# Two-layer graph network, 8 units a core: heads halved by column part, a last unit in halves, square roots on ScalarE, new orders

## Chip, cores and metric

One Trainium2 chip, all 8 of its cores. Each core works on its own 8 batch items ("units", 0 to 7) with all the weights; the cores exchange nothing. The metric is the device time of the slowest core in microseconds (us); lower is better.

## The reference

x is (64, 128, 256) in float32, so a core has 8 units of 128 rows by 256 columns. Two layers, each behind a layer norm and a ReLU:

```
h = relu(layernorm(x))
# layer 0: graph attention, one head, over all 128 nodes
hw = h @ W;  s1 = hw . a1;  s2 = hw . a2
e = leaky_relu(s1[i] + s2[j]) * adj
x = x + elu(softmax(e) @ hw + beta * hw)
h = relu(layernorm(x))
# layer 1: attention with 8 heads of 32 columns, masked by adj
q, k, v = split(h @ w_qkv)
p = softmax(where(adj == 0, -inf, q k^T / sqrt(32)))     # per head
o = concat(p v) @ w_proj + b_proj
x = x + o + layernorm(o) * ln_gamma + ln_beta
```

## The kernel before

Every engine has its instruction list written out by hand, as calls of small functions named for one step of one unit (u) or of a pair of units (g = u // 2). Steps on different engines are tied by semaphores, and each function waits for "the n-th time" that a step was done; tables such as `MAXIMA`, `P_TURNS` or `AVS` say which place a unit has in its engine's list, so they repeat the order of the calls. Nothing is scheduled at run time: an engine that waits holds everything behind it in its list.

Layer 0 of a unit: VectorE takes mean and variance (`layer_stats`, `layer_moments`), VectorE or GpSimd subtracts the mean (`centred`, L943 and L1303), TensorE transposes (`z_turn`), ScalarE applies the ReLU (`h_copy`), TensorE multiplies by W (`gat_product`, L367), ScalarE copies with the row's factor (`hw_copy`), then come the leaky scores (`leaky`), their mask and maximum (`e0_masked`), the exponential (`p0_exp`), its scaling by the sum (`p0_scale`, on ScalarE or GpSimd), a transpose (`p0_turn`), the product (`att0`, L397) and the elu on ScalarE and VectorE.

Layer 1: h is split in a high and a low part (`h_high` on ScalarE, `h_low` on VectorE, L956), and each of the 12 products for q, k and v of a pair is 12 matmuls (`three_products`, L320). `scores(u)` (L447) writes the 8 heads into PSUM banks 0 to 3, two heads a bank: head c*4+j lies in bank j at column part c. `maxima(u, s)` (VectorE, L1016) masks four heads and takes their row minimum, `p_exp(u, s)` (ScalarE, L776) exponentiates the same four, `half_inverse` and `p_norm` (GpSimd, L1323) scale them, `p_turn(u, s)` (TensorE, L458) transposes them, `p_t_copy(u, s)` (ScalarE L784 or VectorE L1024) brings them back from PSUM. A half s is heads {2s, 2s+1, 4+2s, 5+2s}, that is, two banks with both column parts; `at` says where a head lies in the tile p. `av(u)` (L475) needs both halves and makes both column parts c of o_t, which `proj(u)` (L491 for the bias, L497) multiplies by w_proj, one matmul a part.

For units 6 and 7 there is no `p_norm`: the inverse sums are spread over the head's columns (`inverse`, `inv_spread`), transposed (`inv_turn`), copied (`inv_copy`, L1047 on VectorE, L792 on ScalarE) and multiplied into the attention output by `normalise` (VectorE, L1055).

The end of a unit: `layer_stats(2, u)` (L931), `layer_moments`, `centre` (L1060) and `residual` (L1067) on VectorE, `add_eps` (L1285) and `inverse_std` (a power of -0.5, L1298) on GpSimd, then `scale_y` and `add_residual` on GpSimd, or for unit 7 `result` (VectorE, L1074), and a store by DMA. `keep_warm` (L503) is dummy work for TensorE in the first 17 us.

```
for s in range(HALF):            # av(u) waits for both halves
    ...
for c in range(C):
    for j in range(HC):
        hh = c * HC + j
        mm = pe.matmul(bk[AV_BANK[u]][j * HD:(j + 1) * HD, c * N:(c + 1) * N],
                       v[g][:, b, hh * HD:(hh + 1) * HD], p_t[u % NP][:, j * C + c, :], ...)
```

## Time and profile before

| what | value |
| --- | --- |
| median of 3 runs | 80.23 us (79.80 to 80.48) |
| the profiled execution, its own time | 79.97 us |
| its span on the slowest core | 78.2 us (cores: 77.2 to 78.2) |
| what lies around the span | 1.8 us |
| TensorE, VectorE, ScalarE, GpSimd busy | 91%, 81%, 71%, 69% of the span |

The profile shows one execution on its slowest core. PE is TensorE, PEld its weight loads, DVE is VectorE, ACT is ScalarE, POOL is GpSimd, SP is SyncE. A matmul's row overlaps the next one's (its end is modelled), so the steps of TensorE are best measured from start to start, as the chain of waits lists them. ScalarE's and VectorE's rows overlap by about a tenth of a microsecond in the same way.

### The profile page before, as it was taken

The page shows a single profiled execution, that of the slowest core. Times are in us where ns is not written, and L with a number is a line of the kernel's source. Part 1 is how long each engine was busy: PE and PEld are TensorE (multiplying, and loading weights), DVE is VectorE, ACT ScalarE, POOL GpSimd, SP SyncE. Part 2 cuts the span into 40 slices and gives each one's busy share as a digit, 9 for nine tenths or more (in the row PEclk, how much of TensorE's full clock was granted, in tenths as well). Part 3 has the DMA queues.
Part 4 walks back from the last instruction along what each step waited for, and adds up shares of the span by engine and source line. Part 5 has one row for each costly group of instructions (what it writes and reads, how often), then busy time and mean ns, then how long its engine had stood idle before and what let it go on. Part 6 is the DMA issues. An engine that isn't in the chain of part 4 may idle for free.

```text
span 78.2 us, 2070 instructions; the slowest of 8 cores (77.2 to 78.2 us)
## 1 busy us (share of the span) xinstructions
PE 71.1 (91%) x637; PEld 56.7 (73%) x637; DVE 62.9 (81%) x299; ACT 55.9 (71%) x217; POOL 53.8 (69%) x99
## 2 busy tenths in 40 slices
PE   3999999999979999999999999999999999998600
PEld 1355886878656896989989988689888779955400
DVE  3083496659979899999999989999879899986670
ACT  0325239999989987499999997999922999952000
POOL 5253049770799768959967799656999598937850
PEclk9999999999999999999999999999999999999975
DMA  0999933441000000000000000000001101120111
GB/s 0 259 203 230 283 132 126 64 66 26 4 0 0 0 0 0 0 0 13 0 0 0 4 0 0 8 0 0 4 8 67 68 1 67 67 73 6 67 67 67
DMA packets 3525, 3.87 MB, mean 50 GB/s; under 512 B 310, under 2 KB 3258, under 8 KB 3514
## 3 DMA queue, kind: packets, MB, share of 16 engines
q1 hardware_dynamic: 2676, 3.02, 14.4%
q10 hardware_dynamic: 838, 0.72, 3.0%
q8 instruction: 5, 0.08, 0.4%
q14 instruction: 6, 0.05, 0.2%
HBM read 2.69 MB, written 1.05 MB: 48 GB/s over the span
## 4 chain that ended last, share of the span: by engine, by line
PE 72%; ACT 13%; DVE 4%; issue 3%; POOL 3%; POOLq 1%; ACTq 0%
PE bank L320 21%; PE bank L503 8%; ACT p L776 7%; PE bank L458 7%; PE score L447 6%; PE bank L367 6%; PE bank L497 4%; PE bank L397 4%; PE bank L361 4%; PE bank L475 3%; ACT p L744 2%; PE bank L338 1%; ACT p_t L784 1%; PE bank L491 1%; PE bank L386 1%
## 5 line engine op out<-in xcount | busy, mean ns | idle before, releaser
L776 ACT ACTIVATE p<-masked,neg_max 128x128 f32<-128x128 f32 x64 | 24.9, 398 | 1.4 <-DVE neg_max L1016 1.4
L1323 POOL TENSOR_TENSOR p<-p,inv_sum 128x512 f32<-128x512 f32 x12 | 12.6, 1050 | 4.1 <-DVE inv_sum L1030 4.1
L1016 DVE CUSTOM_DVE_ANT_0 masked<-score,mask_add 128x128 f32<-128x128 f32 x64 | 14.3, 287 | 0.2 <-PE score L447 0.2
L776 ACT ACTIVATION_READ_ACCUMULATOR p<-masked,neg_max 128x1 f32 x64 | 12.6, 197 | 0.0
L1298 POOL TENSOR_TENSOR rstd<-var_eps,minus_half 128x1 f32<-128x1 f32 (+1 forms) x18 | 11.0, 608 | 0.9
L1285 POOL TENSOR_TENSOR var_eps<-moments,eps 128x1 f32<-128x1 f32 (+1 forms) x18 | 4.2, 231 | 9.3 <-DVE moments L937 8.9
L320 PE MATMUL bank<-h_hi,wq_lo 128*128 128x256 f32 x32 | 9.6, 301 | 0.1
L320 PE MATMUL bank<-h_lo,wq_hi 128*128 128x256 f32 x32 | 9.0, 281 | 0.0
L320 PE MATMUL bank<-h_hi,wq_hi 128*128 128x256 f32 x32 | 9.0, 281 | 0.0
L458 PE MATMUL bank<-ident,p 128*128 128x128 f32 x60 | 8.4, 274 | 0.0
L497 PE MATMUL bank<-wp,inv_t 128*128 128x256 f32 x32 | 8.2, 379 | 0.0
L503 PE MATMUL bank<-warm 128*128 128x512 bf16 x16 | 6.6, 538 | 1.2 <-DVE warm L1077 1.2
L458 PEld LDWEIGHTS bank<-ident,p 128*128 128x128 f32 x60 | 6.8, 141 | 0.5 <-issue 0.2
L367 PE MATMUL bank<-wx,h 128*128 128x258 f32 x28 | 7.0, 380 | 0.0
L320 PEld LDWEIGHTS bank<-h_hi,wq_lo 128*128 128x128 f32 x32 | 6.0, 189 | 0.7 <-issue 0.5
L320 PEld LDWEIGHTS bank<-h_lo,wq_hi 128*128 128x128 f32 x32 | 6.1, 190 | 0.0
L784 ACT ACTIVATE p_t<-bank 128x512 f32<-128x512 f32 x10 | 5.6, 591 | 0.7 <-PE bank L458 0.6
L320 PEld LDWEIGHTS bank<-h_hi,wq_hi 128*128 128x128 f32 x32 | 6.1, 189 | 0.0
L447 PE MATMUL score<-k,q 32*128 32x128 f32 x128 | 5.8, 296 | 0.0
L497 PEld LDWEIGHTS bank<-wp,inv_t 128*128 128x128 f32 x32 | 5.5, 190 | 0.4
L367 PEld LDWEIGHTS bank<-wx,h 128*128 128x128 f32 x28 | 5.2, 190 | 0.8
L447 PEld LDWEIGHTS score<-k,q 32*128 32x128 f32 x128 | 4.3, 185 | 1.6 <-issue 1.0
(130 smaller groups left out, 192.5 us busy)
## 6 DMA issues: line engine op xcount, KB each, us to landing
out_dram<-exp_h SPq DMA_DIRECT2D x7, 128.0 KB, 1.7
wq<-in_L_gnn_w_qkv_dram SPq DMA_DIRECT2D x1, 768.0 KB, 9.1
xs<-in_x_dram SPq DMA_DIRECT2D x2, 256.0 KB, 6.3
xs<-in_x_dram SPq DMA_DIRECT2D x2, 128.0 KB, 3.5
wx<-in_L_gnn_W_dram ACTq DMA_DIRECT2D x1, 256.0 KB, 4.0
xs<-in_x_dram ACTq DMA_DIRECT2D x1, 256.0 KB, 8.6
wp<-in_L_gnn_w_proj_dram SPq DMA_DIRECT2D x1, 256.0 KB, 2.7
lnb<-in_L_gnn_ln_beta_dram SPq DMA_DIRECT2D x1, 128.0 KB, 3.6
```

What stands on the lines that cost most here:

```text
L320: mm = pe.matmul(dst, lhs(i, c), rhs(j, c), start=(n == 0), stop=(n == 3 * C - 1))
L367: mm = pe.matmul(bk[HW_BANK[u]][:, first:last], h[g][:, c, b * N:(b + 1) * N], wx[:, c, first:last], start=(c == 0), stop=(c == C - 1))
L447: mm = pe.matmul(bk[j][:, c * N:(c + 1) * N], q[g][rows, c, tok], k[g][rows, c, tok], start=True, stop=True)
L458: mm = pe.transpose(dst[:, i, :], p[u % NP][:, s * HC + i, :], ident[:, :])
L497: mm = pe.matmul(dst, o_t[u][:, c * N:(c + 1) * N], wp[:, c, :], start=False, stop=(c == C - 1))
L503: pe.matmul(bk[bank][:, :], warm[:, 0:P], warm[:, :], start=True, stop=True)
L776: ins = act.activation(p[u % NP][:, at, :], masked[u % 2][:, at, :], ACT.Exp, scale=-1.0, bias=neg_max[u][:, s, j, c:c + 1], accum_out=sum ...
L784: act.activation(p_t[u % NP][:, s * HC:(s + 1) * HC, :], heads(bk[PT_BANK[u, s]])[:, :, :], ACT.Copy).then_inc(p_t_act, 1)
L1016: ins = dve.tensor_tensor_reduce(masked[u % 2][:, s * HC + j * C + c, :], src[:, j, c, :], mask_add[:, :], 1.0, HIGHEST, ALU.add, ALU.min, ...
L1285: pool.tensor_tensor(var_eps[k][g][:, cols], moments[k][g][:, cols, 1], eps[:, cols], ALU.add).then_inc(eps_added[k], 1)
L1298: pool.tensor_tensor(rstd[k][g][:, cols], var_eps[k][g][:, cols], minus_half[:, cols], ALU.pow).then_inc(rstd_ready[k], 1)
L1323: pool.tensor_tensor(dst, dst, inv.unsqueeze(3).broadcast_to([P, HC // HALF, C, N]), ALU.mult).then_inc(p_normed, 1)
```

## The change

- A half is now a column part: half s is heads 4s to 4s+3, which lie in all four score banks at column part s. `av_products(u, c)` waits for half c alone, and the tiles p, sums and neg_max are in plain head order. The number, shape and kind of these instructions stay as they are.
- For unit 7, attention output and projection are cut in two: `av_half(7, 0)` and `av_half(7, 1)` into two different banks, `normalise_half` (128 columns each), `proj_half`. Part 0 is done before `av(6)`.
- For units 6 and 7, GpSimd's `add_eps` and `inverse_std` go; ScalarE takes the square root (`deviation_of`) and VectorE the reciprocal (`inverse_deviation`). Before them stands `sqrt_set`, a dummy square root, and with it a second table load on ScalarE.
- Every engine's list gets a new order (the tables too), work changes engines, and PSUM banks are assigned anew. `centred` on GpSimd: 4 units (2, 5, 6, 7) where 2 were. `p0_scale` on GpSimd: units 0, 3, 5, 6 where 1 and 3 were. PSUM copies of 512 columns (q, k, v, p_t): 16 on ScalarE and 12 on VectorE where 14 and 14 were. `o_t_copy`: 1 on ScalarE and 5 on VectorE where 4 and 2 were. `norm`: 3 on VectorE where 1 was. The spreading of unit 6's inverse sums goes from GpSimd to VectorE. The order of units in layer 1 goes from 0, 1, 3, 4, 5, 2, 6, 7 to 1, 0, 4, 2, 5, 3, 6, 7. The number of dummy matmuls is 17 in both.

```diff
-AVS = turns(0, 1, 3, 4, 5, 2, 6, 7)
+AVS = turns(1, 0, 4, 2, 5, 3, (7, 0), 6, (7, 1))
...
-Z_POOL = [turns(5, 6),
+Z_POOL = [turns(2, 5, 6, 7),
...
+            def av_products(u, c, bank):
+                g, b = of(u)
+                if (u, c) in P_T_ACT:
+                    pe.wait_ge(p_t_act, P_T_ACT[u, c])
+                else:
+                    pe.wait_ge(p_t_dve, P_T_DVE[u, c])
+                for j in range(HC):
+                    hh = c * HC + j
+                    mm = pe.matmul(bank[j * HD:(j + 1) * HD, c * N:(c + 1) * N], v[g][:, b, hh * HD:(hh + 1) * HD],
+                                   p_t[u % NP][:, hh, :], start=True, stop=True)
+                return mm
...
+            def proj_half(u, c):
+                dst = bk[PROJ_BANK[u]][:, 0:D]
+                if c == 0:
+                    pe.matmul(dst, pick[:, :], bias_parts[:, :], start=True, stop=False)
+                wait_o_t((u, c))
+                mm = pe.matmul(dst, o_t[u][:, c * N:(c + 1) * N], wp[:, c, :], start=False, stop=(c == C - 1))
+                if c == C - 1:
+                    mm.then_inc(proj_done, 1)
...
+            def sqrt_set():
+                act.wait_ge(pool_const, 1)
+                act.activation(first_sqrt[:, :], eps[:, 0:1], ACT.Sqrt)
+
+            def deviation_of(u):
+                g, b = of(u)
+                act.wait_ge(moments_ready[2], MOMENTS[2][u])
+                act.activation(deviation[g][:, b:b + 1], moments[2][g][:, b, 1:2], ACT.Sqrt, bias=eps[:, 0:1]).then_inc(deviation_ready, 1)
...
+                for j in range(HC):
+                    hh = s * HC + j
+                    ins = dve.tensor_tensor_reduce(masked[u % 2][:, hh, :], bk[j][:, s * N:(s + 1) * N], mask_add[:, :], 1.0,
+                                                   HIGHEST, ALU.add, ALU.min, neg_max[u][:, hh:hh + 1])
...
+            def normalise_half(u, c):
+                cols = slice(c * N, (c + 1) * N)
+                dve.wait_ge(av_done, AVS[u, c])
...
+                dve.tensor_tensor(o_t[u][:, cols], bk[AV_HALF_BANK[u, c]][:, cols], inv_t[u][:, cols], ALU.mult).then_inc(o_t_dve, 1)
+
+            def inverse_deviation(u):
+                g, b = of(u)
+                dve.wait_ge(deviation_ready, DEVIATIONS[u])
+                dve.reciprocal(rstd[2][g][:, b:b + 1], deviation[g][:, b:b + 1]).then_inc(rstd_dve, 1)
```

TensorE, the end of its list, before (from unit 2's projection on). `p_t3` and `p3` are unit 7's tiles, `p_t2` is unit 6's.

```order
L491 MATMUL bank7<-bias_parts,pick 128x256
L497 MATMUL bank7<-wp,inv_t2 128x256 x2
L475 MATMUL bank5<-p_t2,v3 32x128 x8
L486 MATMUL bank6<-ident,inv_rep7 128x128 x2
L458 MATMUL bank4<-ident,p3 128x128 x4
L491 MATMUL bank5<-bias_parts,pick 128x256
L497 MATMUL bank5<-wp,inv_t6 128x256 x2
L475 MATMUL bank4<-p_t3,v3 32x128 x8
L491 MATMUL bank4<-bias_parts,pick 128x256
L497 MATMUL bank4<-wp,inv_t7 128x256 x2
```

And now, from unit 3's projection on:

```order
L509 MATMUL bank7<-bias_parts,pick 128x256
L512 MATMUL bank7<-wp,inv_t3 128x256 x2
L476 MATMUL bank6<-p_t3,v3 32x128 x4
L476 MATMUL bank4<-p_t2,v3 32x128 x8
L498 MATMUL bank2<-ident,inv_rep7 128x128 x2
L457 MATMUL bank3<-ident,p3 128x128 x4
L509 MATMUL bank4<-bias_parts,pick 128x256
L512 MATMUL bank4<-wp,inv_t6 128x256 x2
L476 MATMUL bank7<-p_t3,v3 32x128 x4
L519 MATMUL bank6<-bias_parts,pick 128x256
L521 MATMUL bank6<-wp,inv_t7 128x256 x2
```

Unit 3 is now the one that ends beside units 6 and 7, the v product (bank `score1` before) is no longer near the end, part 0 of unit 7 (`p_t3,v3`, x4) stands ahead of unit 6, and its part 1 is the only attention product behind unit 6's projection.

VectorE, the end of its list, before (unit 2's residual to the last result):

```order
L1067 TENSOR_TENSOR z2<-bank7,xs1 128x256
L931 BN_STATS stats2_3<-bank5 128x6
L937 BN_AGGR moments2_3<-stats2_3 128x2
L1055 TENSOR_TENSOR inv_t7<-bank4,inv_t7 128x256
L1060 SCALAR_TENSOR_TENSOR exp_h6<-bank5,moments2_3,gamma 128x256
L1067 TENSOR_TENSOR z6<-bank5,xs3 128x256
L931 BN_STATS stats2_3<-bank4 128x6
L937 BN_AGGR moments2_3<-stats2_3 128x2
L1067 TENSOR_TENSOR z7<-bank4,xs3 128x256
L1060 SCALAR_TENSOR_TENSOR exp_h7<-bank4,moments2_3,gamma 128x256
L1074 SCALAR_TENSOR_TENSOR exp_h7<-exp_h7,rstd2_3,z7 128x256
```

And now:

```order
L961 BN_STATS stats2_3<-bank4 128x6
L1092 TENSOR_TENSOR inv_t7<-bank7,inv_t7 128x128
L967 BN_AGGR moments2_3<-stats2_3 128x2
L1115 TENSOR_TENSOR z6<-bank4,xs3 128x256
L1108 SCALAR_TENSOR_TENSOR exp_h6<-bank4,moments2_3,gamma 128x256
L1097 RECIPROCAL rstd2_3<-deviation3 128x1
L961 BN_STATS stats2_3<-bank6 128x6
L967 BN_AGGR moments2_3<-stats2_3 128x2
L1115 TENSOR_TENSOR z7<-bank6,xs3 128x256
L1108 SCALAR_TENSOR_TENSOR exp_h7<-bank6,moments2_3,gamma 128x256
L1097 RECIPROCAL rstd2_3<-deviation3 128x1
L1122 SCALAR_TENSOR_TENSOR exp_h7<-exp_h7,rstd2_3,z7 128x256
```

The second half of unit 7's normalisation stands behind unit 6's statistics (the first half stands two rows above these); the residual and the centring of unit 6 now stand behind it, with a reciprocal behind them.

ScalarE, the end of its list now (before, the two last copies of p_t and `inv_t7<-bank6` followed each other with nothing between):

```order
L796 ACTIVATE p3,sums7<-masked1,neg_max7 128x128 x8
L804 ACTIVATE p_t2<-bank6 128x512
L804 ACTIVATE p_t3<-bank2 128x512
L813 ACT_TABLE_LOAD
L813 ACTIVATE first_sqrt<-eps 128x1
L822 ACTIVATE inv_t7<-bank2 128x256
L804 ACTIVATE p_t3<-bank3 128x512
L818 ACTIVATE deviation3<-moments2_3,eps 128x1 x2
L829 DMA out_0_dram<-exp_h7 128x256
```

The table load stands behind the last exponentials and two copies, ahead of the copy of unit 7's turned inverse sums.

## Rows read from the trace of the kernel before

**Rows 1.** The page, first part: busy time, share of the span, instructions.
```profile
PE 71.1 (91%) x637; PEld 56.7 (73%) x637; DVE 62.9 (81%) x299; ACT 55.9 (71%) x217; POOL 53.8 (69%) x99
```

**Rows 2.** The chain of waits in order: start us, us, engine, line.
```profile
25.67 3.12 PE bank L320 x24
...
42.74 1.43 PE bank L320 x12
44.17 0.44 PE bank L458 x4
...
57.60 0.12 PE bank L491
57.72 0.86 PE bank L497 x4
58.59 0.66 PE score L447 x16
59.24 0.57 PE bank L475 x16
...
66.89 1.55 ACT p L776 x8
```

**Rows 3.** Busy time by stretch: us, then PE, PEld, DVE, ACT, POOL, clock, DMA.
```profile
26.00:44.00 18.00, 18.00 (x186) 16.40 (x185) 17.56 (x100) 16.08 (x69) 14.11 (x18) 1.00 0.01 2
44.00:60.00 16.00, 16.00 (x199) 13.61 (x198) 14.68 (x69) 12.83 (x58) 13.49 (x21) 1.00 0.01 3
60.00:74.00 14.00, 13.21 (x145) 10.23 (x143) 11.93 (x56) 9.71 (x40) 10.63 (x22) 1.00 0.17 58
```

**Rows 4.** Timeline of the first layer, ScalarE and VectorE: start us, us, engine, line.
```profile
11.94 0.38 ACT L721 ACTIVATE h<-bank 128x256 f32<-128x256 f32 x1
...
23.67 0.36 ACT L727 ACTIVATE h_hi<-bank 128x256 fp32r<-128x256 f32 x1
...
25.12 0.41 DVE L956 SCALAR_TENSOR_TENSOR h_lo<-score,h_hi 128x256 fp32r<-128x256 f32 x1
```

**Rows 5.** Groups by shape: line, engine, operation, count | busy, mean ns | idle before.
```profile
L776 ACT ACTIVATE p<-masked,neg_max 128x128 f32<-128x128 f32 x64 | 24.9, 398 | 1.4 <-DVE neg_max L1016 1.4
L1016 DVE CUSTOM_DVE_ANT_0 masked<-score,mask_add 128x128 f32<-128x128 f32 x64 | 14.3, 287 | 0.2 <-PE score L447 0.2
...
L1024 DVE COPY p_t<-bank 128x512 f32<-128x512 f32 x5 | 3.4, 671 | 0.0
...
L1303 POOL TENSOR_SCALAR z<-xs,moments 128x256 f32<-128x256 f32 x2 | 2.3, 1140 | 0.7 <-DVE moments L937 0.7
...
L943 DVE TENSOR_SCALAR z<-xs,moments 128x256 f32<-128x256 f32 x6 | 2.1, 361 | 0.1
...
L715 ACT ACT_TABLE_LOAD x1 | 1.3, 1283 | 3.1 <-issue 3.1
```

**Rows 6.** Timeline of the end, all engines; in brackets the idle before.
```profile
63.56 0.19 PEld L491 LDWEIGHTS bank<-bias_parts,pick 128*128 128x128 f32 x1 [0.20 <-ACT inv_t L788]
...
69.74 0.38 ACT L792 ACTIVATE inv_t<-bank 128x256 f32<-128x256 f32 x1 [0.84 <-PE bank L486]
...
70.28 0.19 PEld L491 LDWEIGHTS bank<-bias_parts,pick 128*128 128x128 f32 x1 [0.37 <-DVE inv_t L1055]
...
72.65 0.39 PE L491 MATMUL bank<-bias_parts,pick 128*128 128x256 f32 x1 [0.55 <-DVE inv_t L1055]
...
73.93 0.43 DVE L931 BATCH_NORM_STATS2 stats<-bank 128x6 f32<-128x256 f32 x1 [0.62 <-PE bank L497]
...
74.50 0.40 DVE L1067 TENSOR_TENSOR z<-bank,xs 128x256 f32<-128x256 f32 x1
...
74.82 0.47 DVE L1060 SCALAR_TENSOR_TENSOR exp_h<-bank,moments,gamma 128x256 f32<-128x256 f32 x1
74.93 0.55 POOL L1298 TENSOR_TENSOR rstd<-var_eps,minus_half 128x1 f32<-128x1 f32 x1
75.51 0.48 DVE L1074 SCALAR_TENSOR_TENSOR exp_h<-exp_h,rstd,z 128x256 f32<-128x256 f32 x1 [0.22 <-POOL rstd L1298]
```

805 lines of the change are left out of this document (405 added, 400 removed).

## Prediction

> **What bounds the kernel now.** I read the page's busy shares first, then the chain of waits, then busy time by stretch, and last the timeline of the two ends of the program. TensorE is busy for 71.1 of 78.2 us [rows 1]. The reader is to see in the chain that from the first query product at 25.67 us on it runs along TensorE, with pieces that follow each other without a gap (42.74 plus 1.43 is 44.17), and that it leaves TensorE only near 61 us for ScalarE, whose last exponentials start at 66.89 and take 1.55 [rows 2]. By stretch TensorE fills 18.00 of 18 us and 16.00 of 16 us up to 60 us; VectorE fills 17.56 and 14.68 of the same [rows 3]. So in the middle there is no wait of TensorE to win, and VectorE is close behind. From 60 to 74 us nobody is full, and TensorE's few visible waits lie there [rows 3, 6].
>
> The matmul work of the two kernels is the same. The pieces of the chain give its prices [rows 2]: 1.43 us for a q, k or v product (12 matmuls), 0.44 for a half's transposes, 0.66 for a unit's scores, 0.57 for its attention product, 0.12 and 0.86, together 0.98, for bias and projection. The end can therefore move only by (a) when the first query product starts, (b) the waits inside TensorE's list behind it, (c) what comes after the last product. I go through them so.
>
> **(a) The first layer, to the first query product.** ScalarE is the engine that this stage follows: from 11.94 to the first `h_high` at 23.67 it does 33 activations in 11.73 us, 0.36 each with small gaps [rows 4]. In the new order the same stretch holds 33 as well: one `p0_scale` fewer (two go to GpSimd, one comes), one `leaky` more. Between the first and second `h_high` one `leaky` fewer stands in the way, so the second comes about 0.3 earlier. Behind it comes VectorE's `h_low` (25.12, 0.41 us), after which the product starts at 25.67 [rows 2, 4]; the product now also waits for unit 7's `leaky`, which is the next activation and takes no longer than that `h_low`. Against this stands the centring of unit 2: GpSimd needs 1.14 us for what VectorE does in 0.36 [rows 5], so unit 2's transpose is some 0.8 late, and unit 0's score transpose stands behind it in TensorE's list. If ScalarE idles for all of it, it costs 0.8; since other activations (unit 3's copy, unit 1's leaky) are at hand, I take 0.1. Sum of (a): -0.3 + 0.1 = -0.2, bounds -0.7 (all gaps of the stretch gone too) and +0.8.
>
> **(b) TensorE from there on.** Up to 60 us: 0 for TensorE by the full stretches. What could spoil it is VectorE. The change gives VectorE three more `o_t` copies and two more `norm`, each some 0.4 us, and takes away two copies of 512 columns (0.67 each [rows 5]) and two centrings (0.36 each): 2.0 - 1.3 - 0.7 = 0, to which the halved normalisation, unit 6's spread and two reciprocals add about 0.7, all near the end. Between 26 and 60 us VectorE has 34 - 32.24 = 1.8 us to spare [rows 3]. I cost it at nothing; bound from above 1.5 us (a rival below), from below 0.
>
> The halves by column part cost nothing by themselves: same 64 maskings of 287 ns and 64 exponentials of 398 ns [rows 5], other addresses. An unlike address pattern could make GpSimd's scaling quicker or slower; it waits often before its work, so a tenth on it hides.
>
> At the end, the scores of unit 7 move forward in TensorE's list. Behind them stood 3 attention products, 4 projections, 4 half transposes, 1 v product and 2 transposes of inverse sums (0.22 each, half of 0.44): 1.71 + 3.92 + 1.76 + 1.43 + 0.44 = 9.3 us. Now there are 5, 5, 5, none and 2: 2.85 + 4.90 + 2.20 + 0.44 = 10.4 us. So the last exponentials can start 1.1 us earlier against the end of TensorE's list, and ScalarE stops holding the end. What TensorE waited for there were the `o_t` of unit 5 (0.20), the normalisation of unit 6 (0.37) and the normalisation of unit 7 (0.55) [rows 6]: 1.1 us. In the new order unit 5's projection stands behind unit 2's; unit 6's normalisation (0.42) has behind it an inverse-sum transpose and a half transpose (0.66); and the second normalisation of unit 7 has the bias and the first part's product in front of it (0.12 and 0.43). All three are covered: -1.1, bounds -1.4 (issue gaps too) and -0.4 (only unit 7's wait goes, and not all).
>
> ScalarE's new table load stands in that place. The load of before took 1283 ns [rows 5], and ScalarE sat idle 0.84 us before the copy of unit 7's inverse sums [rows 6]. If the last exponential ends 5.5 us or more before the last product, as before (68.4 to 73.9), two copies of about 0.5, the load 1.28 and a small square root 0.2 end 2.5 us after it; TensorE's transpose of unit 7's inverse sums comes at about the same time, since it stands behind unit 3's projection and unit 6's product. I cost the load at 0, with 0.1 us of cover left.
>
> The Trainium skill (ScalarE: Activation LUTs, "What ACT_TABLE_LOAD costs") speaks against that: it prices a switch of set at about 2.66 us, 1.28 of load and 1.38 of drain. The one load in this trace agrees with the 1.28; no row shows a drain. With the drain the copy would be about 1.3 us late; this is the third rival below.
>
> **(c) After the last product.** Here the change costs. Behind unit 6's projection TensorE has 0.29 (half an attention product), 0.12, 0.43 and 0.43: 1.3 us. VectorE has in the same time the statistics of unit 6, the half normalisation, moments, residual, centring and the reciprocal; with each row shortened by the tenth that it overlaps the next, 0.35 + 0.3 + 0.15 + 0.35 + 0.4 + 0.15 = 1.7 us before unit 7's statistics may start. Before, they waited 0.62 us for TensorE [rows 6]; now they wait for VectorE's own list: +0.4, with a semaphore's delay +0.5. Bounds 0 and +0.9.
>
> The square root itself gives nothing for unit 7. Before, statistics at 73.93, residual at 74.50 and centring to 75.29 ran beside GpSimd's power, which ended at 75.48, and the result began at 75.51 [rows 6]. Now the square root hides behind residual and centring (0.75 us; no row shows one of 128x1, and it is surely under the 0.38 of a copy of 256 columns), but the reciprocal (0.1 to 0.2) follows the centring on the same engine: 75.29 + 0.15 is where the power ended. 0, bounds -0.15 and +0.2. The last store is the same.
>
> **Sum.** -0.2 - 1.1 + 0.5 + 0 = -0.8 us on the profiled execution's 79.97 us (span 78.2): 79.2 us. That execution lies 0.26 under the median of 80.23; on the median the same sum gives 79.4. I name 79.2.
>
> **Rivals.** Second, the reordering wins more than the visible waits: TensorE's rows are drawn with modelled ends, so a stretch that reads full can hide small waits, and ScalarE's 12.83 of 16 us [rows 3] says it was starved there. One tenth of a microsecond at each of the 8 units' scores and transposes gives another 0.8 to 1.0: 78.3 us. Against it: the pieces of the chain repeat to a few hundredths.
>
> Third, the table load (or a late last exponential) holds unit 7's inverse sums: 1.2 us late, everything behind it late by as much less the 0.1 of cover: 79.2 + 1.1 = 80.3 us, no change. The 0.84 us of idle time speaks against, the short cover for it.
>
> Fourth, the start: unit 2's late centring idles ScalarE for its whole 0.8 us, and (a) becomes +0.6: 80.0 us, no change. For it speaks that ScalarE was full there; against it that there is other work in its list.
>
> Fifth, slower: VectorE becomes the bound between 44 and 60 us. The scores of a unit may not start before both halves of the unit before are masked, four maskings a half at 0.21 from start to start, 0.84. If VectorE comes to a unit's masking one 512-column copy (0.6) and one half (0.84) late, TensorE stands 1.4 us. VectorE has 1.8 us to spare there; from the second such step on it is spent, and two of them cost 2.9 us against the gain of 0.8: 79.2 + 2.9 = 82.1 us; a single one, 80.6. In favour: VectorE at 92% to 98% of those stretches [rows 3], and a list that is another in every place. Against: its load there does not grow.
>
> That the change doesn't do what it says is in (c): the roots on ScalarE are worth nothing at the end, and only free GpSimd of four small steps.
>
> **Chances.** Forecast 0.45; wins more 0.15; table load 0.12; start 0.16; VectorE slower 0.12. A measurement of this kernel tells about 1% from no change: faster is under 79.43, slower above 81.03. The forecast at 79.2 lies near that line, so I give three quarters of it to faster: 0.34 + 0.15 and a little of the others, 0.51. Same: 0.11 + 0.12 + 0.15, 0.38. Slower: 0.11. For the range, 78.1 leaves out half of the second case, 80.9 the fifth and a bit of the third and fourth.
>
> **What would show it.** Right: the first query product at 25.2 to 25.6 us; TensorE full up to 60; no wait of over 0.2 us of TensorE for a normalisation; unit 7's scores near 60.5 us (62.3 before); the last exponential's end near 67; the table load ended before unit 7's transposed inverse sums are there; unit 7's statistics at about 73.1 with no wait for TensorE before them. Wrong: waits of TensorE's loads for neg_max or a VectorE copy between 40 and 60 us; ScalarE idle by 0.5 us or more near 12.5; the copy of unit 7's inverse sums issued right behind the square root with TensorE waiting; or statistics of unit 7 that still wait for TensorE.

## The result and the profile after

The changed kernel takes 79.07 us in the median of its four executions (78.84, 78.88, 79.27 and 87.77) where the kernel before takes 80.08 beside it (79.80 to 80.48). In some executions of either kernel one or two cores get their inputs a few microseconds late or run at a lower granted clock, as in the one of 87.77; the comparisons and the times below leave those out (which makes the median 78.88), but for e2, all of whose executions had one core about 2 us behind the others, so that its ratio says too much. The ratio is 0.9863, 95% interval 0.9822 to 0.9905: faster by 1.4%, or 1.1 us.

The profiled execution of the changed kernel took 79.27 us, with a span of 77.4 on the slowest core. Busy shares of the page, to be held against [rows 1]:

```profile
PE 69.6 (90%) x636; PEld 56.4 (73%) x637; DVE 62.5 (81%) x304; ACT 57.3 (74%) x218; POOL 54.4 (70%) x96
```

Busy time by stretch, columns as in [rows 3]:

```profile
26.00:44.00 18.00, 18.00 (x190) 16.87 (x188) 17.45 (x90) 14.83 (x65) 15.93 (x24) 1.00 0.01 2
44.00:60.00 16.00, 16.00 (x193) 13.51 (x186) 14.94 (x89) 14.06 (x61) 11.91 (x16) 1.00 0.04 11
60.00:74.00 14.00, 12.72 (x152) 9.37 (x149) 12.80 (x55) 11.25 (x41) 10.37 (x20) 1.00 0.13 44
```

TensorE is as full up to 60 us as before. In the last stretch VectorE is now as full as TensorE: busy for 12.80 of 14 us where it was for 11.93.

The groups that answer to [rows 5], by shape (line, engine, operation, count, busy, mean ns, idle before):

```profile
L796 ACT ACTIVATE p<-masked,neg_max 128x128 f32<-128x128 f32 x64 | 24.8, 391 | 0.0
L1045 DVE CUSTOM_DVE_ANT_0 masked<-bank,mask_add 128x128 f32<-128x128 f32 x64 | 14.5, 284 | 0.9 <-ACT p L796 0.7 <-PE bank L446 0.2
...
L1356 POOL TENSOR_SCALAR z<-xs,moments 128x256 f32<-128x256 f32 x4 | 4.8, 1206 | 0.0
...
L813 ACT ACT_TABLE_LOAD x1 | 1.3, 1283 | 0.0
...
L818 ACT ACTIVATE deviation<-moments,eps 128x1 f32<-128x1 f32 x2 | 0.6, 294 | 2.3 <-DVE moments L967 2.3
...
L1097 DVE RECIPROCAL rstd<-deviation 128x1 f32<-128x1 f32 x2 | 0.3, 153 | 0.0
```

Two steps of the prediction can be read at once. The exponentials no longer wait for VectorE (1.4 us of idle time before, 0.0 now; the pressure has turned round, VectorE's maskings wait 0.7 for the exponentials). And the new small operations have prices: 294 ns for a root of 128x1, 153 for a reciprocal.

The timeline of the end, answering to [rows 6]. First ScalarE, then VectorE, then TensorE and its weight loads:

```profile
67.00 1.25 ACT L804 ACTIVATE p_t<-bank 128x512 f32<-128x512 f32 x2
68.27 1.28 ACT L813 ACT_TABLE_LOAD   x1
69.56 0.20 ACT L813 ACTIVATE first_sqrt<-eps 128x1 f32<-128x1 f32 x1
69.80 0.38 ACT L822 ACTIVATE inv_t<-bank 128x256 f32<-128x256 f32 x1
```

```profile
71.22 0.43 DVE L961 BATCH_NORM_STATS2 stats<-bank 128x6 f32<-128x256 f32 x1 [0.26 <-PE bank L512]
...
72.60 0.15 DVE L1097 RECIPROCAL rstd<-deviation 128x1 f32<-128x1 f32 x1
72.76 0.43 DVE L961 BATCH_NORM_STATS2 stats<-bank 128x6 f32<-128x256 f32 x1
...
74.25 0.48 DVE L1122 SCALAR_TENSOR_TENSOR exp_h<-exp_h,rstd,z 128x256 f32<-128x256 f32 x1
```

```profile
60.59 0.73 PE L446 MATMUL bank<-k,q 32*128 32x128 f32 x16
...
65.72 0.38 PEld L476 LDWEIGHTS bank<-p_t,v 128*32 128x32 f32 x16 [0.33 <-issue]
...
68.53 0.59 PEld L476 LDWEIGHTS bank<-p_t,v 128*32 128x32 f32 x24 [0.33 <-issue]
69.32 0.20 PEld L498 LDWEIGHTS bank<-ident,inv_rep 128*128 128x128 f32 x2 [0.20 <-issue]
...
71.11 0.16 PEld L476 LDWEIGHTS bank<-p_t,v 128*32 128x32 f32 x8 [0.33 <-DVE exp_h L1108]
...
71.69 1.03 PE L521 MATMUL bank<-wp,inv_t 128*128 128x256 f32 x4
```

The exponentials are over when the two copies start at 67.00; before they went on to 68.44 [rows 2]. The load and its dummy root end at 69.76, and the transposed inverse sums are copied at 69.80 with no wait in brackets. Unit 7's statistics start at 72.76 right behind a reciprocal, with no wait for TensorE where [rows 6] had 0.62. The three waits of TensorE for an `o_t` or a normalisation are gone; one other wait of 0.33 is named, for unit 3's centring (e9 looks at it).

**Four stages.** When a core starts depends on when its inputs land, which differs by tenths between cores and executions. So I cut every core's timeline into four stages that start behind that: (1) from the first product with the first layer's weights to the first query product, (2) from there to unit 7's statistics, (3) from those to the start of unit 7's result, (4) from the issue of unit 7's store to the end of the span. Between 3 and 4 lies the result itself, from its start to the issue of the store; it has a column of its own, as it isn't the same everywhere. Stage 1 is given as the lowest of the eight cores, since a late input still disturbs some; the others are medians over the eight cores of the profiled execution.

| kernel | stage 1 | stage 2 | stage 3 | result | stage 4 | sum | ratio to before, 95% |
|---|---|---|---|---|---|---|---|
| before | 16.05 | 48.24 | 1.58 | 0.51 | 2.18 | 68.56 |  |
| after | 15.67 | 47.40 | 1.49 | 0.52 | 2.48 | 67.56 | 0.986 (0.982 to 0.991) |
| e1 unit 7 whole | 15.68 | 47.90 | 1.50 | 0.52 | 2.20 | 67.80 | one time, 79.2 us |
| e2 power on GpSimd, last | 15.67 | 47.38 | 3.26 | 0.52 | 2.18 | 69.01 | 1.028 (see above) |
| e3 e1 and halves by bank | 15.67 | 47.91 | 1.49 | 0.52 | 2.18 | 67.77 | one time, 78.9 us |
| e4 centring of unit 2 on VectorE | 15.39 | 47.37 | 1.50 | 0.52 | 2.52 | 67.30 | 0.982 (0.977 to 0.987) |
| e5 power on GpSimd, first | 15.68 | 47.38 | 1.65 | 0.86 | 2.86 | 68.43 | 0.997 (0.992 to 1.002) |
| e6 before, with the roots | 16.06 | 48.18 | 1.49 | 0.52 | 2.13 | 68.38 | 1.002 (0.997 to 1.006) |
| e7 no store of unit 6 | 15.68 | 47.34 | 1.50 | 0.52 | 2.18 | 67.22 | 0.983 (0.976 to 0.990) |
| e8 table load later | 15.68 | 47.37 | 1.50 | 0.51 | 2.39 | 67.45 | 0.986 (0.979 to 0.993) |
| e9 e4 and unit 3's centring first | 15.39 | 47.35 | 1.50 | 0.69 | 2.46 | 67.39 | 0.989 (0.982 to 0.996) |
| e10 three table loads | 15.68 | 51.20 | 1.50 | 0.52 | 2.14 | 71.04 | 1.035 (1.030 to 1.040) |
| e11 new orders alone | 15.67 | 47.94 | 1.58 | 0.86 | 2.70 | 68.75 | 1.004 (0.999 to 1.009) |
| e12 best of these | 15.40 | 47.45 | 1.49 | 0.51 | 2.28 | 67.13 | 0.981 (0.978 to 0.984) |

The sum of the changed kernel is 1.00 under that of before, in line with the 1.1 us of the ratio. The gain is -0.38 in stage 1, -0.84 in stage 2, -0.09 in stage 3, and +0.30 is lost again in stage 4.

### The profile page after: what moved, and what is told of

The parts are those of the page before. It is cut to its first block, busy times and chain, and to the rows that moved or that the text cites. A ratio compares the mean times of both kernels' runs of the same rounds, so it can differ in the third digit from the quotient of the medians.

```text
span 77.4 us, 2066 instructions; the slowest of 8 cores (75.8 to 77.4 us)
## 1 busy us (share of the span) xinstructions
PE 69.6 (90%) x636; PEld 56.4 (73%) x637; DVE 62.5 (81%) x304; ACT 57.3 (74%) x218; POOL 54.4 (70%) x96
## 3 DMA queue, kind: packets, MB, share of 16 engines
HBM read 2.69 MB, written 1.05 MB: 48 GB/s over the span
## 4 chain that ended last, share of the span: by engine, by line
PE 69%; DMA 9%; ACT 7%; DVE 5%; POOL 3%; issue 2%; SPq 1%; DVEq 0%
PE bank L319 22%; PE bank L457 10%; DMA xs<-in_x_dram 9%; PE bank L512 8%; PE bank L446 7%; PE bank L476 6%; PE bank L396 4%; PE bank L360 4%; PE bank L366 4%; ACT p L767 2%; POOL z L1356 2%; PE bank L509 1%; PE bank L392 1%; DVE stats L961 1%; SPq L277 1%
## 5 line engine op out<-in xcount | busy, mean ns | idle before, releaser
L1045 DVE CUSTOM_DVE_ANT_0 masked<-bank,mask_add 128x128 f32<-128x128 f32 x64 | 14.5, 284 | 0.9 <-ACT p L796 0.7
L1351 POOL TENSOR_TENSOR rstd<-var_eps,minus_half 128x1 f32<-128x1 f32 (+1 forms) x16 | 10.2, 635 | 0.9
L1338 POOL TENSOR_TENSOR var_eps<-moments,eps 128x1 f32<-128x1 f32 (+1 forms) x16 | 3.5, 221 | 10.1 <-DVE moments L967 10.0
L457 PE MATMUL bank<-ident,p 128*128 128x128 f32 x64 | 9.4, 279 | 0.0
L366 PE MATMUL bank<-wx,h 128*128 128x258 f32 x32 | 7.8, 380 | 0.1
L804 ACT ACTIVATE p_t<-bank 128x512 f32<-128x512 f32 x11 | 6.4, 592 | 2.0 <-PE bank L457 1.8
L360 PE MATMUL bank<-ident,z 128*128 128x128 f32 x32 | 6.1, 279 | 1.2 <-POOL z L1356 1.2
L512 PE MATMUL bank<-wp,inv_t 128*128 128x256 f32 x28 | 7.1, 379 | 0.0
L446 PE MATMUL bank<-k,q 32*128 32x128 f32 x128 | 5.8, 296 | 0.0
L360 PEld LDWEIGHTS bank<-ident,z 128*128 128x128 f32 x32 | 3.9, 140 | 2.6 <-POOL z L1356 1.5
```

Source lines behind the costliest of these rows:

```text
L360: mm = pe.transpose(bk[Z_BANK[k][u]][:, c * N:(c + 1) * N], z[u][:, c * P:(c + 1) * P], ident[:, :])
L366: mm = pe.matmul(bk[HW_BANK[u]][:, first:last], h[g][:, c, b * N:(b + 1) * N], wx[:, c, first:last], start=(c == 0), stop=(c == C - 1))
L446: mm = pe.matmul(bk[j][:, c * N:(c + 1) * N], q[g][rows, c, tok], k[g][rows, c, tok], start=True, stop=True)
L457: mm = pe.transpose(dst[:, i, :], p[u % NP][:, s * HC + i, :], ident[:, :])
L512: mm = pe.matmul(dst, o_t[u][:, c * N:(c + 1) * N], wp[:, c, :], start=False, stop=(c == C - 1))
L804: act.activation(p_t[u % NP][:, s * HC:(s + 1) * HC, :], heads(bk[PT_BANK[u, s]])[:, :, :], ACT.Copy).then_inc(p_t_act, 1)
```

## The experiments

**e1, unit 7's attention output and projection whole.** The cut in two is taken back, the rest stays.

```diff
-AVS = turns(1, 0, 4, 2, 5, 3, (7, 0), 6, (7, 1))
+AVS = turns(1, 0, 4, 2, 5, 3, 6, 7)
...
-            av_half(7, 0)
+            pe.wait_ge(p_t_act, P_T_ACT[7, 0])
...
-            av_half(7, 1)
-            proj_half(7, 0)
-            proj_half(7, 1)
+            av(7)
+            proj(7)
...
-            normalise_half(7, 0)
-            normalise_half(7, 1)
+            normalise(7)
```

> The changed kernel with unit 7 in one piece again: av(7) where its second half stood, one normalisation of 256 columns, one projection; everything else as changed. My theory: the cut hides the wait for the last normalisation. Whole, TensorE makes 0.57 us of product instead of 0.29 behind unit 6's projection and then stands about 0.45 us for the normalisation: from the first query product to unit 7's statistics 47.38 us (median of the cores) becomes 47.9 to 48.1, and the time rises by 0.5 to 0.7 us. Rival (the cut is worth nothing, since VectorE's own list of statistics, residual and centring of unit 6 ends at the same time anyway): 47.4 to 47.5 and within 0.1 us.

Measured: stage 2 is 47.90 against 47.40, so the cut is worth 0.50 there. VectorE's timeline near the end of this kernel:

```profile
70.81 0.43 DVE L960 BATCH_NORM_STATS2 stats<-bank 128x6 f32<-128x256 f32 x1 [0.56 <-PE bank L512]
...
73.07 0.43 DVE L960 BATCH_NORM_STATS2 stats<-bank 128x6 f32<-128x256 f32 x1 [0.37 <-PE bank L512]
```

Without the cut VectorE waits for TensorE again ahead of unit 7's statistics (0.37), and the statistics of units 6 and 7 lie 2.25 us apart (median of the cores) where the cut brings them to 1.53. But stage 4 is 2.20 and not 2.48. Net, the cut is worth 0.24 of the sum, where 0.5 to 0.7 of the time was expected.

**e2, the last two powers back on GpSimd**, each where the new list had room for it: unit 6's ahead of its scaling, unit 7's last.

```diff
-RSTDS_DVE = turns(6, 7)
+RSTDS_DVE = turns()
...
-            sqrt_set()
...
-            deviation_of(6)
-            deviation_of(7)
...
-            inverse_deviation(6)
...
-            inverse_deviation(7)
...
+            add_eps(2, 6)
+            inverse_std(2, 6)
             scale_y(6)
             add_residual(6)
+            add_eps(2, 7)
+            inverse_std(2, 7)
```

> The changed kernel with the deviations of units 6 and 7 as before: sum with eps and power of -0.5 on GpSimd, no square roots, no second table load, no reciprocal on VectorE. My theory: the roots are worth nothing either way, since the power ended where the centring does; from unit 7's statistics to its result 1.49 us becomes 1.5 to 1.6, and unit 7's statistics come 0.1 us earlier, as a reciprocal leaves VectorE's list: time within 0.15 us. Rival 1 (the roots gain): slower by 0.4 us or more, because unit 6's scaling and adding on GpSimd stand between the two powers and push unit 7's back. Rival 2 (the table load costs): faster by 0.3 us or more.

Measured: stage 3 is 3.26, 1.77 more than in the changed kernel, and the rest of the stages but the last is untouched. It is the first rival, for the reason that it gives; my 1.5 to 1.6 missed. GpSimd's end, and below it VectorE's last instruction:

```profile
76.01 0.72 POOL L1393 TENSOR_TENSOR exp_h<-exp_h,z 128x256 f32<-128x256 f32 x1
76.69 0.19 POOL L1333 TENSOR_TENSOR var_eps<-moments,eps 128x1 f32<-128x1 f32 x1
76.96 0.55 POOL L1346 TENSOR_TENSOR rstd<-var_eps,minus_half 128x1 f32<-128x1 f32 x1
```

```profile
77.54 0.48 DVE L1119 SCALAR_TENSOR_TENSOR exp_h<-exp_h,rstd,z 128x256 f32<-128x256 f32 x1 [1.89 <-POOL rstd L1346]
```

GpSimd goes from unit 6's add to unit 7's deviation without a gap, and that power is ready 1.9 us after VectorE could have used it. That is no fair price for the roots yet, since another place in the list may serve better. Hence e5 and e6.

**e3, e1 and the halves by bank again.** The four heads of a half are those of two banks, as before, in masking, exponential, reciprocal and scaling.

```diff
-                for j in range(HC):
-                    hh = s * HC + j
-                    ins = dve.tensor_tensor_reduce(masked[u % 2][:, hh, :], bk[j][:, s * N:(s + 1) * N], mask_add[:, :], 1.0,
+                for j in range(2):
+                    for c in range(C):
+                        at = s * HC + j * C + c
+                        ins = dve.tensor_tensor_reduce(masked[u % 2][:, at, :], bk[2 * s + j][:, c * N:(c + 1) * N], mask_add[:, :], 1.0,
```

> As e1_unit7_whole (unit 7 in one piece), and the halves are banks again as before the change: heads 2s, 2s+1, 4+2s, 5+2s, the attention product waits for both halves. Compared with e1 it is the grouping of the heads alone. My theory: nothing, within 0.1 us of e1 in the stretch from the first query product to unit 7's statistics, since number and shape of the instructions are the same. Rival (the plain order makes maskings, scalings or transposes quicker, or the finer wait lets TensorE start attention products earlier): 0.3 us or more slower than e1, with a mean of the scaling on GpSimd or of the maskings that differs by over 2%.

Measured: 15.67, 47.91, 1.49, 2.18, all within 0.02 of e1. Which heads make a half is worth nothing by itself; it is only what lets the cut of unit 7 start from one half.

**e4, the first layer's centring of unit 2 on VectorE.**

```diff
-Z_POOL = [turns(2, 5, 6, 7),
+Z_POOL = [turns(5, 6, 7),
...
-Z_DVE = [turns(0, 1, 3, 4),
+Z_DVE = [turns(0, 1, 3, 2, 4),
```

> The changed kernel with the centring of unit 2 on VectorE again (behind unit 3's), one off GpSimd. My theory: TensorE waited 1.2 us for GpSimd's z of unit 2 and ScalarE 1.1 us behind it; ScalarE leads this stage, so the first query product comes 0.3 to 0.7 us earlier and the time falls by as much. Rival (the stage has slack that takes it up: the order of the later exponentials or the query product's own waits end last): the first query product moves by under 0.15 us and so does the time.

Measured: stage 1 falls by 0.28 to 15.39, a little less than the 0.3 to 0.7 expected, stage 2 stays. On the slowest core of the changed kernel the trace shows the chain: GpSimd's power (0.70) and two centrings, TensorE waiting for the first of them, ScalarE waiting for TensorE; the last row is its first query product.

```profile
10.37 0.70 POOL L1351 TENSOR_TENSOR rstd<-var_eps,minus_half 128x2 f32<-128x2 f32 x1
11.05 2.40 POOL L1356 TENSOR_SCALAR z<-xs,moments 128x256 f32<-128x256 f32 x2
...
12.38 0.44 PE L360 MATMUL bank<-ident,z 128*128 128x128 f32 x2 [1.22 <-POOL z L1356]
...
12.96 0.37 ACT L761 ACTIVATE e<-bank,hw 128x128 f32<-128x128 f32 x1 [1.08 <-PE bank L385]
...
25.36 0.47 PE L319 MATMUL bank<-h_hi,wq_lo 128*128 128x256 f32 x1
```

On this core the statistics of units 2 and 3 came late, one of them waiting for its input, so the wait of ScalarE is 1.08 and stage 1 takes 16.43, longer than before; on five of the eight cores stage 1 is at its lowest and the same wait 0.34. In e4 it is gone on those.

**e5, the powers on GpSimd, but first.**

```diff
+            add_eps(2, 6)
+            inverse_std(2, 6)
             add_residual(3)
+            add_eps(2, 7)
+            inverse_std(2, 7)
             scale_y(6)
             add_residual(6)
```

> The changed kernel with the deviations of units 6 and 7 back on GpSimd (sum with epsilon, power), both powers ahead of GpSimd's last scaling and last two adds but one. Stage from unit 7's statistics to its result 1.49 in the changed kernel, 3.26 in e2, where unit 7's power stood last on GpSimd. Theory A (the roots give unit 7 nothing; e2 lost by the place of the power in GpSimd's list): the power of unit 7 ends about where its reciprocal does now, the stage is 1.5 to 1.7, and GpSimd ends unit 6 at about 75.6 instead of 74.3 (its list from the third last add on is 0.7 + 0.2 + 0.5 + 0.2 + 0.5 + 0.6 + 0.7 from 72.0), so the last store leaves some 0.8 later than now, by unit 6's: median 79.7 to 80.0. Theory B (GpSimd can't hold the four steps in any order): the stage is again over 2.5. Rival C (freed GpSimd time is spare and nothing but e2's order counts): the time is that of the changed kernel, 79.0 to 79.3.

Measured: stage 3 is 1.65 (1.49 in the changed kernel), ratio 0.997. GpSimd's list of this kernel, from unit 6's deviation on:

```profile
72.44 0.19 POOL L1333 TENSOR_TENSOR var_eps<-moments,eps 128x1 f32<-128x1 f32 x1
72.70 0.55 POOL L1346 TENSOR_TENSOR rstd<-var_eps,minus_half 128x1 f32<-128x1 f32 x1
73.22 0.72 POOL L1393 TENSOR_TENSOR exp_h<-exp_h,z 128x256 f32<-128x256 f32 x1
73.90 0.19 POOL L1333 TENSOR_TENSOR var_eps<-moments,eps 128x1 f32<-128x1 f32 x1
74.17 0.55 POOL L1346 TENSOR_TENSOR rstd<-var_eps,minus_half 128x1 f32<-128x1 f32 x1
74.68 0.61 POOL L1388 TENSOR_TENSOR exp_h<-exp_h,rstd 128x256 f32<-128x256 f32 x1
75.37 0.78 POOL L1393 TENSOR_TENSOR exp_h<-exp_h,z 128x256 f32<-128x256 f32 x1
```

And VectorE's last instruction beside it:

```profile
74.75 0.83 DVE L1119 SCALAR_TENSOR_TENSOR exp_h<-exp_h,rstd,z 128x256 f32<-128x256 f32 x1 [0.28 <-POOL rstd L1346]
```

Unit 7's deviation comes in time now, but unit 6's add ends at 76.15, 0.54 after unit 7's store was issued at 75.61. The last store is unit 6's, and stage 4 is 2.86. Theory A held in both halves: neither of the two orders tried serves both units, because from 72.44 on GpSimd has 3.7 us of work, and unit 7's store is issued 3.2 after the same point. A third cost was named by no theory: unit 7's result, which takes 0.48 in the changed kernel, takes 0.83 here. It runs beside GpSimd's scaling (74.68 to 75.29) and ends 0.29 behind it. The same is seen in e11 (0.82, beside the scaling) and in e9 (0.67, beside the add), each time ending 0.28 or 0.29 behind GpSimd's pass; in the kernels where GpSimd is done by then it takes 0.48. What of GpSimd's work slows it was not tested. The time, 80.1, lies a tenth over the range of theory A. Together the roots are worth 0.87 of the sum here, and 1.1% by the ratios: 0.16 in stage 3, 0.34 in the result, 0.38 in stage 4.

**e6, the kernel before with the roots alone**, the load behind ScalarE's last copy.

```diff
             p_t_copy(7, 1)
+            sqrt_set()
+            deviation_of(6)
+            deviation_of(7)
             store(7)
...
+            inverse_deviation(6)
             layer_stats(2, 7)
...
             centre(7)
+            inverse_deviation(7)
             result(7)
...
-            add_eps(2, 6)
-            inverse_std(2, 6)
...
-            add_eps(2, 7)
-            inverse_std(2, 7)
```

> The kernel before with one part of the change: square roots on ScalarE and reciprocals on VectorE for units 6 and 7, the table load behind ScalarE's last copy (where ScalarE is idle for 5 us). Theory A (the prediction's: the root is worth nothing at the end by itself): statistics to result 1.58 before, 1.45 to 1.6 here; the stage up to unit 7's statistics 48.2 as before; the whole within 0.3 of the kernel before, 79.8 to 80.3. Theory B (the roots are what shortens the end, because GpSimd's last steps at 74.66 and 74.93 start late behind unit 6's add): the result starts 0.3 to 0.5 earlier, 1.1 to 1.3 from statistics to result, and the time is 79.4 to 79.7. Theory C (VectorE's two reciprocals lie in its bound list): 0.1 to 0.2 slower, 80.1 to 80.4.

Measured: stage 3 goes from 1.58 to 1.49, stage 2 by -0.06, the sum by -0.18, ratio 1.002 (0.997 to 1.006). In the old order the roots are worth nothing that the times can show, theory A. The timeline of VectorE says why:

```profile
72.50 0.43 DVE L949 BATCH_NORM_STATS2 stats<-bank 128x6 f32<-128x256 f32 x1 [0.62 <-PE bank L502]
...
74.88 0.43 DVE L949 BATCH_NORM_STATS2 stats<-bank 128x6 f32<-128x256 f32 x1 [0.55 <-PE bank L502]
```

The statistics of units 6 and 7 lie 2.4 us apart there, and unit 3's add is long done: GpSimd's four small steps, scaling and add fit between.

**e7, without the store of unit 6.**

```diff
-            store(6)
...
-            sp.wait_ge(out_stored, 16 * B)
+            sp.wait_ge(out_stored, 16 * (B - 1))
```

> The changed kernel without the store of unit 6 (its rows of the output stay unwritten). From the issue of unit 7's store to the end of the span it is 2.18 (median of the eight cores) before and 2.48 in the changed kernel, where unit 6's store is issued 0.4 ahead of unit 7's; in e1, e3 and e6, where it is 0.8 to 1.0 ahead, 2.2. Theory A (the two stores lie on each other): 2.15 to 2.25 on every core, stages before it as in the changed kernel (47.4, 1.49), time 0.2 to 0.3 below it, 78.8. Theory B (the later end of the store has nothing to do with unit 6; it spreads with how the cores' ends fall on each other): 2.4 to 2.5 again, from 2.15 to 2.7 by core, time 79.0 to 79.1.

Measured: stage 4 is 2.18, between 2.09 and 2.25 on all eight cores, where the changed kernel has 2.48 (2.16 to 2.63). Theory A. The changed kernel ends unit 6's add 0.46 ahead of the issue of unit 7's store (median of the cores); with 0.75 in e12 stage 4 is 2.28, with 0.89 in e1 2.20, with 1.07 in e6 2.13, with 1.43 before 2.18. The times (78.68 and 78.90) are too few to show 0.3 us; the stage shows it.

The packets of the two stores tell more. In the changed kernel the last packet of unit 7's store ends 1.41 behind its issue, in e7 1.40 (medians of the cores), and unit 6's last packet ends only about 0.1 after unit 7's first has started. So the data of unit 7 move as fast beside unit 6's store as alone. The 0.3 lies behind the last packet, up to the end of the span: 1.05 in the changed kernel, 0.78 in e7. Nearness alone is not enough for it either: on three cores of the changed kernel stage 4 is 2.16 to 2.27 with the same 0.46 between. What else it takes is open.

**e8, the table load behind ScalarE's last copy.**

```diff
-            sqrt_set()
             inv_copy(7)
             p_t_copy(7, 1)
+            sqrt_set()
```

> The changed kernel with the table load behind ScalarE's last copy instead of ahead of its copy of the transposed inverse sums of unit 7. In the profile the load (1.28) and its first root end at 69.76, and the transposed inverse sums are there at 69.76, so the cover is used up to the last tenth. Theory A (load hidden in either place): the load runs 70.8 to 72.1, the first root to 72.3, unit 6's root starts at 72.3 instead of 72.02, its reciprocal 72.7 instead of 72.60: stages 47.4 and 47.5 up to unit 7's statistics, statistics to result 1.49; time that of the changed kernel within 0.15. Theory B (the load delays the copy of the inverse sums now, though no wait shows): the first half's normalisation starts earlier, the stage falls by 0.1 to 0.3, and the time by as much. Rival C: unit 6's reciprocal now comes late on VectorE and the stage rises by 0.2 to 0.3.

Measured: 47.37 and 1.50, ratio 0.986 as the changed kernel. The load is hidden in either place, theory A.

**e9, unit 3's centring ahead of the first half's normalisation**, with e4's edit.

```diff
-            residual(2)
-            normalise_half(7, 0)
-            centre(3)
+            centre(3)
+            normalise_half(7, 0)
+            residual(2)
...
+                wait_o_t((u, c))
                 if c == 0:
                     pe.matmul(dst, pick[:, :], bias_parts[:, :], start=True, stop=False)
-                wait_o_t((u, c))
```

> The changed kernel with the centring of unit 2 in the first layer on VectorE (as in e4, worth 0.28 up to the first query product) and, near the end, the centring of unit 3 in VectorE's list ahead of the first half's normalisation and the residual of unit 2; the bias product of unit 7 waits for the first half's normalisation. This takes away TensorE's wait of 0.33 (for the centring of unit 3, ahead of the second half of unit 7's v product). Theory A (VectorE's list behind the projection of unit 6 binds the end, TensorE's last projection ends with it): the wait goes and the stage from first query product to unit 7's statistics stays 47.3 to 47.4; time as e4, 78.8. Theory B (TensorE binds there): the stage falls by 0.2 to 0.35 to 47.05 to 47.2, time 78.5. Rival C: normalising later costs TensorE as much as it wins, 47.5 or more.

Measured: stage 2 is 47.35, no gain, and the result takes 0.69 instead of 0.52, as GpSimd's last add now ends later beside it (see e5). TensorE's timeline of e9 around the second half of unit 7's v product:

```profile
69.25 0.44 PE L498 MATMUL bank<-ident,inv_rep 128*128 128x128 f32 x2
...
71.04 0.43 PE L476 MATMUL bank<-p_t,v 128*32 128x128 f32 x8
```

The product starts 1.79 behind the transposes of the inverse sums. In the changed kernel it is 71.11 less 69.32, the same 1.79. So the wait of 0.33 that the trace put down to unit 3's centring cost nothing: the loads of the two v products before it that follow a projection (65.72 and 68.53) show the same 0.33, put down to issue. What ended last was the queue behind unit 6's projection, and the centring was only the last semaphore of those that the trace could name. The number came out as theory A says, but not for its reason alone: VectorE and TensorE reach unit 7's statistics together (reciprocal ended at 72.75, last product at 72.72 in the changed kernel), so e9 doesn't tell which of them binds.

**e10, three table loads for one.**

```diff
                 act.activation(first_sqrt[:, 0:1], eps[:, 0:1], ACT.Sqrt)
+                act.activation(first_sqrt[:, 1:2], eps[:, 0:1], ACT.Exp)
+                act.activation(first_sqrt[:, 2:3], eps[:, 0:1], ACT.Sqrt)
```

> The changed kernel with three table loads for one ahead of ScalarE's copy of unit 7's transposed inverse sums (root, exponential, root on one number each). One load and its number are 1.28 + 0.2 in the profile. Theory A (the cover of the load is used up to the tenth: the first load's root ends at 69.76 and the transposed sums are there at 69.76): the two more push the copy 2.9 to 3.0 later, VectorE's two half normalisations and TensorE's last projection with it, of which some tenths are taken back by VectorE's other work: stage up to unit 7's statistics 49.8 to 50.4, time 81.5 to 82.1. Theory B (there is cover of a microsecond and more): 48.4 or less, time under 80.2. Theory C (a load costs more than its 1.28, by draining or by code that comes over the memory): over 50.6.

Measured: stage 2 is 51.20 (50.37 to 51.48 by core), 3.8 more, ratio 1.035. ScalarE's timeline on one core:

```profile
67.55 1.28 ACT L813 ACT_TABLE_LOAD   x1
...
69.05 1.28 ACT L814 ACT_TABLE_LOAD   x1
...
70.55 1.28 ACT L815 ACT_TABLE_LOAD   x1
```

A switch and its number cost 1.50 from start to start, 3.0 for two, so there was no cover left: theory A for the mechanism. But the stage lost 3.8. On another core, busy time by stretch (columns as above), and TensorE's rows:

```profile
60.00:70.00 10.00, 10.00 (x131) 7.82 (x128) 8.59 (x39) 9.91 (x34) 6.77 (x14) 1.00 0.12 39
70.00:73.00 3.00, 0.40 (x2) 0.00 (x0) 0.65 (x3) 2.71 (x6) 0.77 (x2) 0.92 0.16 53
73.00:77.00 4.00, 2.88 (x13) 1.59 (x13) 2.48 (x11) 0.59 (x2) 2.67 (x4) 0.50 0.10 33
```

```profile
69.37 1.03 PE L512 MATMUL bank<-wp,inv_t 128*128 128x256 f32 x4
73.09 0.66 PE L476 MATMUL bank<-p_t,v 128*32 128x128 f32 x8 [2.69 <-DVE exp_h L1110]
...
74.05 1.91 PE L521 MATMUL bank<-wp,inv_t 128*128 128x256 f32 x4
```

TensorE stands for 2.69 us, its granted clock falls from 1.00 to 0.50 (2.4 to 1.2 GHz), and its last projection takes 1.91 where unit 6's took 1.03. The v product takes 0.66 for 0.43. From the start of that product to the end of the projection it is 2.87 where the changed kernel has 1.61 (71.11 to 72.72): 1.26 on top of the loads. On that core the statistics come 51.42 behind the query product; on the first one, where the last projection took 1.49 and the same stretch 2.07, 50.57. So theory C's number came, by a mechanism that none of the three named.

**e11, the new orders alone.** The edits of e3 and e5 together.

> The changed kernel with all but the new orders taken back: heads halved by bank, unit 7's v product, normalisation and projection whole, both powers on GpSimd as in e5. Theory A (the last stretch's gain is the cut and the roots, and the orders only the gain in the first layer): up to the first query product 15.68 as in the changed kernel; up to unit 7's statistics 47.9 as in e1 and e3; unit 6's store is the last, issued at about 1.0 behind where e1 issues unit 7's, so the time is e1's and 0.7 to 0.9, 79.9 to 80.2: no different from the kernel before. Theory B (the orders bring most): 79.2 to 79.5. Rival C (the roots are worth something only beside the cut, since the halves bring unit 7's statistics 0.5 nearer to unit 6's): the loss against e1 is 0.3 or less, 79.4 to 79.6.

Measured: ratio 1.004 (0.999 to 1.009), sum 0.19 over before. The orders gain 0.38 in stage 1 and 0.30 in stage 2, and give 0.35 back in the result, which runs beside GpSimd's scaling as in e5, and 0.52 in stage 4, because unit 6's store is the last (its add ends 0.55 behind the issue of unit 7's). Against e3, which differs by the roots alone, the sum is 0.98 higher: the roots are worth as much without the cut (0.87 with it, e5), so rival C is out, and theory A holds.

**e12, three edits together.** e4's, unit 3's deviation on ScalarE and VectorE too, and unit 6's centring and reciprocal ahead of its residual.

```diff
-RSTDS_DVE = turns(6, 7)
+RSTDS_DVE = turns(3, 6, 7)
...
             inv_copy(7)
+            deviation_of(3)
             p_t_copy(7, 1)
...
             centre(3)
+            inverse_deviation(3)
             layer_stats(2, 6)
...
-            residual(6)
             centre(6)
             inverse_deviation(6)
+            residual(6)
...
-            add_eps(2, 3)
-            inverse_std(2, 3)
```

> The changed kernel with three edits that the runs so far point to: the centring of unit 2 of the first layer on VectorE (0.28 up to the first query product in e4); the deviation of unit 3 too on ScalarE and VectorE (GpSimd loses 0.77 of its list between 70.05 and 74.3); unit 6's centring and reciprocal ahead of its residual. Theory A (the last store ends 0.3 later when unit 6's store is issued 0.4 ahead of it, and GpSimd's list sets when that one leaves): unit 6's store is issued 0.8 to 1.0 ahead of unit 7's, issue to end 2.15 to 2.25; up to the first query product 15.4; up to unit 7's statistics 47.4 to 47.5 (a wait of 0.05 for unit 6's root); statistics to result 1.49; together 0.5 to 0.6 under the changed kernel, median 78.4 to 78.7. Theory B (the reciprocal and the root of unit 3 lie on the bound lists of VectorE and ScalarE): up to unit 7's statistics 47.6 to 47.8, and the time as e4, 78.7 to 79.0.

Measured: 78.46 us in the median, 0.981 (0.978 to 0.984) of before, stages 15.40, 47.45, 1.49, 2.28. GpSimd's last instruction on its slowest core:

```profile
72.86 0.72 POOL L1401 TENSOR_TENSOR exp_h<-exp_h,z 128x256 f32<-128x256 f32 x1
```

The add of unit 6 ends at 73.58 and unit 7's store is issued at 74.33: 0.75 apart. Stage 4 gave back 0.20 of the 0.30, stage 1 0.27, stage 2 lost 0.05: 0.43 under the changed kernel by the sum, a little less than the 0.5 to 0.6 expected. It is the fastest of the versions, but its interval touches that of the changed kernel (0.982 to 0.991), so only the stages show that the step is one.

## Why the prediction came out

It named 79.2 us and faster; it is 79.07 and faster (78.88 without the longest execution). The total is right, but several of its terms are not. Term by term:

**(a), the first layer: -0.2 predicted, -0.38 measured, by other parts than those named.** The prediction put its -0.3 between the first `h_high` and the query product, and nothing on the 33 activations before it, since they are 33 in both lists. From the first `h_high` to the query product it is 2.00 before and 1.86 now: -0.14. The 33 activations were the larger part. e4, freed of unit 2's centring, shows it, its rows to be held against 11.94 and 23.67 in [rows 4]:

```profile
11.47 0.36 ACT L761 ACTIVATE e<-bank,hw 128x128 f32<-128x128 f32 x1
...
22.69 0.36 ACT L750 ACTIVATE h_hi<-bank 128x256 fp32r<-128x256 f32 x1
```

That is 11.22 for 11.73, and from the start of the second `hw_copy` to the first `h_high`, on every core with the lowest stage 1, 11.60 for 12.12: -0.52, where 0 was named. Of this, 0.23 are a wait of ScalarE that before has in this stage and e4 has not; the rest isn't traced to one instruction. GpSimd's centring costs 0.28 where 0.1 was named. The row of 1.14 against 0.36 had the danger in it, and the fourth rival's 0.8 came on one core, the slowest of the profiled execution: its ScalarE waits 1.08 ahead of 12.96, which is one of the signs that the prediction named for being wrong, and its stage 1 takes 0.38 more than before and not less. That its first query product at 25.36 lies in the window that was named is luck: its first product with the first layer's weights started 0.69 earlier (8.93) than on the core of [rows 2] (9.62).

**(b), TensorE's list: -1.1 predicted, -0.87 measured; (c), what comes behind it: +0.5 predicted, 0 measured.** Together -0.6 was named and stage 2 shows -0.84. The named signs of (b) are there: TensorE full to 60 us, scores of unit 7 near 60.6, the last exponentials done by 67.0, no wait for a normalisation. On the two slowest cores TensorE's last product ends 48.23 behind the first query product before and 47.36 now. The step that failed is (c): VectorE's own list was to end 0.4 to 0.5 after TensorE's, and the two end together (72.75 and 72.72), as close as before. Both lists were mis-sized: VectorE's, priced at 1.7, takes 1.54 from start to start, and TensorE's behind unit 6's projection (71.18 to 72.72), priced at 1.3, takes 1.54 too. e11 and e1 split the stage: 0.30 is the orders', 0.50 the cut's. The step costed at nothing, VectorE's load between 26 and 60 us, did cost nothing (17.45 and 14.94 busy for 17.56 and 14.68); the fifth rival didn't come.

**The table load: 0 predicted with 0.1 of cover, 0 measured with none to spare** (e8, e10). The third rival leaned on the Trainium skill (ScalarE: Activation LUTs, "What ACT_TABLE_LOAD costs") and its 1.38 us of drain. The rows disagree: the dummy root starts 0.01 behind the end of the load, and e10's two further switches cost 1.50 each with their number. The measurement decides; a switch costs 1.28 here.

**The halves by column part: 0 predicted, 0 measured** (e3).

**The roots: the step that failed most.** The prediction said that they are "worth nothing at the end, and only free GpSimd of four small steps". It looked at unit 7 alone, and for unit 7 alone it was nearly right (-0.09 in e6; e5's power costs 0.16 in stage 3). What it left out is that in the new order GpSimd has unit 3's add and unit 6's two passes behind unit 6's moments. With the four small steps (1.6 us) between them, unit 6's add ends after unit 7's result, the last store is unit 6's, and unit 7's result runs slower beside GpSimd's scaling. By the sums the roots alone are worth 0.18 (e6, 1.002) and the orders alone lose 0.19 (e11, 1.004); both together, without the cut, take 0.79 off (e3, whose one time is 78.9). The four steps were the price of the reordering.

**The last store: "the same" predicted, 0.30 later measured.** Shown by e7: it comes from unit 6's store, which now leaves about 0.5 ahead of unit 7's instead of 1.4. The cut of unit 7, worth 0.50 in stage 2, is worth 0.24 at the end for this reason.

So the total was near by luck, because misses stood against each other: stages 1 to 3 gained 1.31 where 0.8 was summed, and stage 4 took 0.30 back.
